# Attention, routing and experts in one kernel: the last 512 queries in two halves, a shorter way to the experts, and a deeper expert loop

## The edit

The last 512 queries become two iterations of 256. In these a tile of 128x512 holds two heads of 256 queries. An iteration's routing is spread anew over the next one's units where that one is short, and the last iteration adds its bias unit by unit. The first three rows of each expert are loaded back from `by_rank` before the last rows are sent; products with 0/1 matrices add those of the last 256 tokens and pick the tails from them. Idle products are put into waits of TensorE. The loop of experts runs the first product one chunk further ahead, and the second product has the hidden rows as its weights, so its result comes out with tokens on the partitions and is not turned. At the end VectorE adds the two results of the second and third quarter of the tokens.

```diff
-UNITS = B * (S // HALF) * NG
+ITS = [(0, 0, 4), (0, 4, 4), (1, 8, 4), (1, 12, 2), (1, 14, 2)]
+UNITS = ITERS * ITER_UNITS
+TILES = [(u, c, j) for u in range(UNITS) for c in range(KC) for j in range(ITS[u // ITER_UNITS][2])]
...
             for c in range(NE):
+                if c == 2:
+                    sp.wait_ge(rows_sent, 2 * LAST_TOKENS * 16)
+                    sp.dma_start(heads_old[:], by_rank.rearrange("(e r) d -> e r d", e=NE)[:, 0:TAIL, :]
+                                 ).then_inc(heads_loaded, 16)
...
+                if it == LAST:
+                    pool.wait_ge(heads_loaded, 16)
                 for k in range(2):
-                    for t in range(it * ST, (it + 1) * ST):
+                    for t in range(first, first + nt):
                         pool.indirect_dma_start(out=by_rank, in_=pay[k][:, t, :], in_offset=None,
...
+                for i in range(2 if nt < ST else 1):
+                    for j in range(GROUP):
+                        tile = TILES[STARTS[g] + j][2]
+                        hh = tile + 2 * i
+                        last = nc.tensor.matmul(GROUPS[g % BUFS][:, j, i * nt * P:(i + 1) * nt * P],
+                                                k_set[b][rows, pair, c * P:(c + 1) * P],
+                                                q_all[rows, pair, tok:tok + nt * P], start=True, stop=True)
...
-            turn_y(last_it)
-            route_logits(last_it)
-            route_ranks(last_it)
+            pe.wait_ge(var_ready, 2 * LAST + 1)
+            keep_clock_up(5)
+            turn_y(LAST)
+            route_logits(LAST)
+            pe.wait_ge(logits_read, ITERS)
+            keep_clock_up(5)
+            route_ranks(LAST)
...
+            nc.tensor.matmul(SLOTS[5][0:NH, 0:ROWF], ident[0:NH, 0:NH], heads_old[:], start=True, stop=False)
             for k in range(2):
-                for t in range(NT):
-                    last = nc.tensor.matmul(SLOTS[4][0:NP, 0:ROWF], tail_hit[:, k, t, :], pay[k][:, t, :],
+                for t in range(LAST_TILES):
+                    last = nc.tensor.matmul(SLOTS[5][0:NH, 0:ROWF], head_hit[:, k, t, :], pay[k][:, LAST_TOKENS + t, :],
...
+            nc.tensor.matmul(SLOTS[4][0:NP, 0:ROWF], head_sel[0:NH, :], heads[:], start=True, stop=True).then_inc(tails_ready, 1)
+            pe.wait_ge(tails_copied, 1)
+            keep_clock_up(6)
+            pe.wait_ge(rows_sent, 2 * NT * 16)
+            keep_clock_up(6)
             pe.wait_ge(tails_sent, 16)
-            keep_clock_up(8)
+            keep_clock_up(12)
             turn_rows(0)
+            keep_clock_up(2)
             first_product(0)
+            turn_rows(1)
             for c in range(NE - 1):
-                turn_rows(c + 1)
-                second_product(c, SLOTS[4], ALL_ROWS)
                 first_product(c + 1)
-                pe.wait_ge(y_copied, c + 1)
-                if c > 0:
-                    pe.wait_ge(y_ready, c)
-                turn_out(c, SLOTS[5], range(BLOCK))
+                if c + 2 < NE:
+                    turn_rows(c + 2)
+                pe.wait_ge(w2_loaded[c % 2], 16 * (c // 2 + 1))
+                pe.wait_ge(gelu_done, (c + 1) * FC)
+                if c >= 2:
+                    pe.wait_ge(y_ready, c - 1)
+                for t in range(BLOCK):
+                    last = second_product(c, SLOTS[4 + c % 2], t)
+                last.then_inc(chunk_done, 1)
...
-                    last = nc.tensor.matmul(slot, w2_g[c % 2][:, f, :], h_t[c % 2][:, f, cols],
+                    last = nc.tensor.matmul(slot[:, t * P:(t + 1) * P], h_t[c % 2][:, f, t * P:(t + 1) * P],
+                                            w2_g[c % 2][:, f, :], start=(f == 0), stop=(f == FC - 1))
...
+                if it >= 0 and u % ITER_UNITS == 0:
+                    center(it)
+                    if short:
+                        copy_unit(u)
+                    first_norm(it)
+                    if short:
+                        take_unit(u)
+                    else:
+                        second_norm(it)
+                        read_unit(u)
...
+            for q in ADDED:
+                dve.wait_ge(slots_loaded[q], 16)
+                tiles = slice(ST * q, ST * (q + 1))
+                nc.vector.tensor_tensor(slots[:, tiles, 0:E], slots[:, tiles, 0:E], slots[:, tiles, E:2 * E], ALU.add
+                                        ).then_inc(y_added, 1)
```

More of the change, by code:

```diff
@@ L44 @@
 KC = S // P
-UNITS = B * (S // HALF) * NG
+ST = HALF // P
+ITS = [(0, 0, 4), (0, 4, 4), (1, 8, 4), (1, 12, 2), (1, 14, 2)]
+ITERS = len(ITS)
 ITER_UNITS = NG
-ITERS = UNITS // ITER_UNITS
-ST = HALF // P
+UNITS = ITERS * ITER_UNITS
+LAST = ITERS - 1
+LAST_TOKENS, LAST_TILES = ITS[LAST][1:]
 VW = 16
@@ L58 @@
 NP = (NE - 1) * TAIL
+NH = NE * TAIL
 SAFE = 36.0
-CONST_STEPS = 24
+CONST_STEPS = 26
 SPLITS = {1: (1, 0), 2: (1, 1), 4: (0, 0), 5: (0, 1)}
-TILES = UNITS * KC * GH
+TILES = [(u, c, j) for u in range(UNITS) for c in range(KC) for j in range(ITS[u // ITER_UNITS][2])]
+CHUNK_AT = [n for n, (_, _, j) in enumerate(TILES) if j == 0]
 GROUP = 2
 BUFS = 3
-STARTS = list(range(0, TILES, GROUP))
+STARTS = list(range(0, len(TILES), GROUP))
 NGROUPS = len(STARTS)
-ENDS = STARTS[1:] + [TILES]
 RING = 16
 VALUES = [[] for _ in range(NGROUPS)]
-for m in range(TILES // GH):
-    VALUES[(GH * (m + 1) - 1) // GROUP].append(m)
+for m, at in enumerate(CHUNK_AT):
+    VALUES[(at + ITS[m // KC // ITER_UNITS][2] - 1) // GROUP].append(m)
 def build(nc, x_rows, x_t, w_qkv_t, bias_toeplitz, bias_last, gamma, beta, wr_t, w1, w2, out):
@@ L167, in build @@
         tail_to = sb("tail_to", [P, 1], I32)
-        tail_hit = sb("tail_hit", [P, 2, NT, NP])
+        head_slot = sb("head_slot", [P, NH])
+        head_hit = sb("head_hit", [P, 2, LAST_TILES, NH])
+        heads_old = sb("heads_old", [NH, ROWF])
+        heads = sb("heads", [NH, ROWF])
+        head_at = sb("head_at", [P, NE])
+        head_t = sb("head_t", [P, 2, NE])
+        head_pos = sb("head_pos", [P, 2])
+        head_ok = sb("head_ok", [P, 1])
+        head_sel = sb("head_sel", [P, NP])
         tail_rows = sb("tail_rows", [NP, ROWF])
@@ L266, in build @@
         slots_known = sem("slots_known")
-        w_loaded = [sem(f"w_loaded{i}") for i in range(2)]
+        w1_loaded = [sem(f"w1_loaded{i}") for i in range(2)]
+        w2_loaded = [sem(f"w2_loaded{i}") for i in range(2)]
         chunk_done = sem("chunk_done")
@@ L281, in build @@
         hits_known = sem("hits_known")
+        heads_loaded = sem("heads_loaded")
+        heads_ready = sem("heads_ready")
+        heads_copied = sem("heads_copied")
+        sel_known = sem("sel_known")
+        y_added = sem("y_added")
         tails_ready = sem("tails_ready")
@@ L483, in inverse_roots @@
                 nc.gpsimd.tensor_tensor(rstd[:, 0:n], var_eps[:, 0:n], expo[:, 0:n], ALU.pow).then_inc(rstd_ready, 1)
-            for it in range(ITERS):
+            for it, (_, first, nt) in enumerate(ITS):
                 for k in range(2):
@@ L488, in _ @@
                     settle(pool)
-                    inverse_roots(ST)
+                    inverse_roots(nt)
                 pool.wait_ge(x1_ready, it + 1)
                 settle(pool)
-                tiles = slice(it * ST, (it + 1) * ST)
+                tiles = slice(first, first + nt)
                 nc.gpsimd.tensor_copy(pay[1][:, tiles, 0:E], pay[0][:, tiles, 0:E]).then_inc(pay_copied, 1)
@@ L543, in _ @@
                     scatter(c, range(BLOCK))
-            for i in range(2):
-                pool.wait_ge(y_ready, NE + i)
+            for t in range(BLOCK):
+                pool.wait_ge(y_ready, NE + t)
                 settle(pool)
-                scatter(NE - 1, range(BLOCK // 2 * i, BLOCK // 2 * (i + 1)))
+                scatter(NE - 1, [t])
             for r in range(4):
@@ L670, in score_group @@
             def score_group(g):
[L671 to L679, removed]
-                        pe.wait_ge(k_loaded[b][1], 96)
[L681 to L684, removed]
+                for j in range(GROUP):
+                    u, c, tile = TILES[STARTS[g] + j]
+                    b, first, nt = ITS[u // ITER_UNITS]
+                    half, grp = first % KC // ST, u % NG
+                    if c == 0 and tile == 0 and grp == 0:
+                        pe.wait_ge(q_loaded[b][half], 96 + 32 * b)
+                        if first % KC == 0:
+                            pe.wait_ge(k_loaded[b][0], 96)
+                    if first % KC == 0 and grp == 0 and c == KC // 2 and tile == 0:
+                        pe.wait_ge(k_loaded[b][1], 96)
+                for i in range(2 if nt < ST else 1):
+                    for j in range(GROUP):
+                        tile = TILES[STARTS[g] + j][2]
+                        hh = tile + 2 * i
+                        pair, rows = 2 * grp + hh // 2, slice(hh % 2 * HROWS, (hh % 2 + 1) * HROWS)
+                        tok = first % KC * P
```

(186 more changed lines are left out.)

195 lines of the change are left out of this document (78 added, 117 removed).

## The program it belongs to

```python
# x: (2, 1024, 128), 16 heads of 8; all float32
attn = softmax(q @ k.T * 128**-0.5) + rel_bias        # the bias is added behind the softmax
x = layernorm(x + (layernorm(attn @ v) * gamma + beta))
logits = x @ Wr.T                                      # 2048 tokens, 8 experts
topk_vals, topk_idx = top_k(logits, 2); w = softmax(topk_vals)
sort_idx = argsort(topk_idx.reshape(-1)); rev = sort_idx // 2
chunks = x.reshape(2048, 128)[rev].reshape(8, 512, 128)   # sorted rows, cut into 8 equal chunks
h = gelu(einsum('ecd,edf->ecf', chunks, W1))              # d 128, f 512
eo = einsum('ecf,efd->ecd', h, W2).reshape(4096, 128)
x = layernorm(x + zeros.at[rev].add(eo * w.reshape(-1)[sort_idx, None]))
```

## Where the time went without the edit

| | before |
|---|---|
| median of 3 runs | 397.68 us (395.74 to 398.1) |
| the profiled execution: time, span of the trace | 397.5 us, 395.8 us |
| busy: TensorE, ScalarE, VectorE, GpSimd | 342.3, 273.1, 127.6, 113.9 us |
| exponentials of 128x1024 | 256, busy 236.7 us together |
| TensorE's granted clock, as a share, 262 to 285 us / 300 to 307 us / 307 to 362 us | 0.63 / 0.61 / 1.00 |

### Profiler output for the unedited kernel

The page is one execution under the profiler, slowest core; times in us unless marked ns, Lnnn a source line. Parts: engine busy times, 40 slices in busy tenths (PEclk is TensorE's granted clock), DMA queues, the critical chain, the costliest instruction groups (busy, mean ns, idle before and its releaser), DMA issues.

```text
span 395.8 us, 5709 instructions
## 1 busy us (share of the span) xinstructions
PE 342.3 (86%) x2237; PEld 117.2 (30%) x2237; DVE 127.6 (32%) x445; ACT 273.1 (69%) x327; POOL 113.9 (29%) x153
## 2 busy tenths in 40 slices
PE   7789999999999999999999999943567999999570
PEld 4322223222222122222212222212443444545230
DVE  4835014336434116232106232135400323232132
ACT  3579999999999999999999999932012223322013
POOL 9002330301101601101602101503641166655522
PEclk9989999999999999999999999995595999999997
DMA  4675469940030115000100000100112234430153
GB/s 144 180 236 130 118 229 381 331 110 0 2 84 2 54 51 145 0 2 7 49 0 2 2 0 8 47 0 2 34 27 77 80 113 140 147 109 33 50 209 107
DMA packets 21593, 34.07 MB, mean 86 GB/s; under 512 B 2677, under 2 KB 15452, under 8 KB 21436
## 3 DMA queue, kind: packets, MB, share of 16 engines
q1 hardware_dynamic: 15948, 16.62, 14.5%
q0 software_dynamic: 5184, 16.34, 12.3%
q10 hardware_dynamic: 432, 0.72, 0.6%
HBM read 13.11 MB, written 14.27 MB: 69 GB/s over the span
## 4 chain that ended last, share of the span: by engine, by line
PE 42%; ACT 41%; DVE 6%; DMA 4%; issue 3%; POOL 2%; POOLq 0%; DVEq 0%; ACTq 0%; SPq 0%
ACT probs L609 40%; PE bank L692 10%; PE s L886 8%; PE s L892 6%; PE s L683 5%; PE s L907 2%; PE s L945 2%; POOL by_slot L531 1%; PE bank L724 1%; PE bank L753 1%; DVE qk_max L970 1%; PE bank L710 1%; DMA v_aug<-by_slot 1%; DMA xt_sb<-in_x_t 1%; PE s L654 1%
## 5 line engine op out<-in xcount | busy, mean ns | idle before, releaser
L609 ACT ACTIVATE probs<-s 128x1024 f32<-128x1024 f32 x256 | 236.7, 1182 | 6.8 <-PE s L683 5.0
L692 PE MATMUL bank<-probs,v_aug 128*16 128x512 f32 x1024 | 135.7, 602 | 2.0 <-ACT probs L609 0.9
L500 POOL DMA_INDIRECT by_rank<-pay,row_idx x32 | 31.5, 985 | 86.8 <-DVE pay L1163 78.3
L630 ACT ACTIVATE probs<-s 128x512 f32<-128x512 f32 x32 | 19.1, 597 | 50.2 <-PE s L886 50.2
L683 PE MATMUL s<-q_all,toep 64*128 64x512 bf16 x256 | 45.6, 385 | 4.5
L683 PE MATMUL s<-q_all,k_all 64*128 64x512 bf16 x256 | 43.2, 387 | 3.5 <-ACT probs L609 1.1
L531 POOL DMA_INDIRECT by_slot<-xt_sb,meta_to x32 | 30.8, 964 | 23.8 <-DVE xt_sb L1252 16.2
L886 PE MATMUL s<-xt_sb,w_g 128*128 128x512 f32 x64 | 31.4, 637 | 0.9 <-DVE xt_sb L1245 0.9
L892 PE MATMUL s<-probs,w_g 128*128 128x512 f32 (+1 forms) x72 | 29.5, 554 | 0.5 <-ACT probs L630 0.5
L692 PEld LDWEIGHTS bank<-probs,v_aug 128*16 128x16 f32 x1024 | 16.9, 94 | 42.2 <-issue 38.9
L683 PEld LDWEIGHTS s<-q_all,toep 64*128 64x128 bf16 x256 | 11.0, 93 | 60.2 <-ACT probs L609 56.5
(11 more groups left out here) (179 smaller groups left out, 296.8 us busy)
## 6 DMA issues: line engine op xcount, KB each, us to landing
by_rank<-xg POOLq DMA_DIRECT2D x1, 8580.0 KB, 28.1
w_g<-in_w SPq DMA_DIRECT2D x16, 256.0 KB, 3.0
q_all<-part SPq DMA_DIRECT2D x24, 128.0 KB, 5.3
toep<-in_bias_toeplitz SPq DMA_DIRECT2D x1, 2048.0 KB, 9.6
v_aug<-by_slot SPq DMA_DIRECT2D x4, 512.0 KB, 5.4
k_all<-part SPq DMA_DIRECT2D x12, 128.0 KB, 2.4
toep<-part SPq DMA_DIRECT2D x12, 128.0 KB, 2.8
xb<-in_x_rows POOLq DMA_DIRECT2D x1, 1024.0 KB, 7.4
```

The lines of the kernel that those rows point to most:

```text
L500: pool.indirect_dma_start(out=by_rank, in_=pay[k][:, t, :], in_offset=None, out_offset=bass.IndirectOffsetOnAxis(ap=row_idx[:, k, t:t + 1] ...
L609: nc.scalar.activation(probs[:, at:at + size, :], held[:, 0:size, :], ACT.Exp, scale=SCALE).then_inc(probs_ready, 1)
L630: nc.scalar.activation(h_t[c % 2][:, f, :], SLOTS[f], ACT.Gelu).then_inc(gelu_done, 1)
L692: last = nc.tensor.matmul(bank[OW * hh:OW * hh + VW, u % 2, :], v_aug[:, b * KC + c, h * VW:(h + 1) * VW], probs[:, (GH * m + hh) % RING, ...
```

## Expected

ScalarE's exponentials were taken to set the pace until 261 us, then one chain through routing, sends, experts and output; 397.7 - 6 (routing) - 7.5 (sends) - 2.5 (clock) - 3 (loop) + 2 (attention) = 380.7; predicted 381 us, between 375 and 388.

## Measured

Change in run time: -2.8%.

The changed kernel takes 386.19 us (median of 4 runs, 385.43 to 387.08) against 397.14 us (the kernel before, with a fourth run): a ratio of 0.9715, 95% interval 0.9681 to 0.9749. The ratios of the experiments are to 12 other runs of the kernel before, median 397.9 us. One run of the kernel before (492.27 us) and one with the last 512 queries left whole (1076.11 us) were slow ones, and every median, ratio and interval here is of fast runs alone. The profiled execution spans 385.1 us; that of before 395.8 us.

What follows compares the result with a forecast made beforehand.

Steps and rivals of the forecast that it cites:

- the lone chain behind attention: After ScalarE's exponentials, from 261 us: normalising and routing the last 512 tokens, sending their rows, experts and output set the pace.
- Routing: From the last value products to the last weight of the rows: 17 us to an estimated 11, a gain of 6.
- the expert loop: Loop of experts: 0.44 us of transposes leaves each 7.83 us chunk, to about 7.4; over seven chunks a gain of 3 us.
- nearly the limit: Loop of experts: GpSimd, with five indirect transfers per chunk, comes close to setting the pace at about 7.4 us a chunk.
- the sum: Whole kernel: 397.7 - 6 - 7.5 - 2.5 - 3 + 2 = 380.7 us.
- Sends: From the weights to the first gather, 16.7 us: four sends instead of eight, about 9 us; gain 7.5.
- Clock: First expert's eight products, 6.29 us at a granted clock of 0.61: idle products keep it up, gain 2.5 to 3 us.
- Attention: Short iterations: half-width score products and value passes, denser routing work on a nearly full TensorE; 2 us given back.
- TensorE starving ScalarE by 3 us in each of the eight short units: Rival in the short iterations: TensorE waits for VectorE, 24 us lost, time 403; slower by over 1% given 0.03.
- The end: Behind the last eight scatters: VectorE's two additions relieve TensorE but delay VectorE's own statistics; net effect nothing.

## Review

### Why the time came inside the range and one step of the prediction failed

The time forecast was 381 us, between 375 and 388; 386.19 us was measured, so 11 of the 17 us forecast came. The main cause of the gain was called rightly: the lone chain behind attention became shorter. Cutting the last 512 tokens in two left half the tokens to route and half the rows to send when attention ends. Routing fell from 16.0 to 11.2 us and the stretch of the sends from 16.5 to 8.8 us, 12.5 us together, more than the 10.7 us by which the span fell. With the 512 queries left whole and all else of the change kept, the kernel took 394.07 us: the split is worth about 8 us of the 11, the rest of the change by itself about 3.

**The step that failed: the expert loop.** The forecast took the 0.44 us of transposes off a chunk of 7.83 us and said 3 us less. From the first product's end to the load of the results it became 1.55 us more (68.3 to 69.85). The count of TensorE's work was right: a chunk needs 7.44 us of it. GpSimd, with five indirect transfers per chunk, was called "nearly the limit", which is right as a count of its work; what was missed is order. GpSimd runs its program in order, and from the fifth gather on each stands there behind the four scatters of a chunk weighted before. With the first product run ahead by one more chunk, TensorE wants the gathered rows a step sooner, ahead of a second product, while the scatters wait as ever for a second product. So a ring closed: weighting, four scatters, gather, 4.37 us to land, transposes, second product, weighting; 16.73 us for two chunks, where TensorE alone needs 14.9 and the loop of before took 15.65. With the metadata and the gather moved ahead of the scatters, and nothing else changed, the stalls vanished, a chunk took 7.44 us, that stretch shrank to 66.3 us, 3.5 us less, and the kernel took 381.34 us (of the 6.0 us between the two traces, 2.9 lie ahead of the last 512 queries, where nothing was changed). With the loop of before put back into the changed kernel it took 384.69 us. So 2.0 of the 3 us forecast for the loop were there (68.3 to 66.3), and the order of GpSimd's program hid them. That the reordered kernel came out at the forecast 381 us does not bear out the sum: other terms were off too, and its start was faster by 2.9 us.

**Sends: right, 7.7 us for 7.5.** Eight indirect sends became four, and the rows that are sent twice (the tails) were found by products over the last tokens alone instead of over all 32 row tiles. Each send costs GpSimd 0.96 us and 0.30 us between sends, and the tails are now ready before the last send is issued. Four sends fewer gave 5.05 us; the shorter way of the tails gave the rest, 2.7 us, as it did with the 512 queries left whole (16.5 to 13.85 us). By the Trainium skill's page "DMA: Bandwidth & Descriptors", section "SWDGE vs HWDGE vs iDMA", a core of GpSimd computes the descriptors of such transfers in software; the trace agrees, with 0.96 us of GpSimd for each send and the sends one after another.

**Routing: right in kind, 4.8 us for 6.** Work per token nearly halved (an update of the rows went from 1.14 to 0.62 us), but short steps did not (the copy of the logits from 0.19 to 0.17 us), and one wait is new: the logits are ready at 271.41 us and copied at 272.17, since VectorE's program has an instruction ahead of the copy that waits for GpSimd. Before, the logits came later than that instruction.

**Clock: right in the traces, 3.2 us for 2.5 to 3.** Idle products, whose result nobody reads, were to keep TensorE's clock up for the first expert. Without the added ones the first expert's eight products took 6.20 us at a granted clock of 0.60; with them 3.67 us at 1.00. That is one execution of each kernel: two of the four runs without them, at 385.5 and 385.98 us, were as fast as those with them, and why is open. Those put into the routing brought nothing (11.21 us with, 10.97 without). By the Trainium skill's page "TensorE: Matmul & The Clock Gate", Part 1, the gate knows two rates, 1.2 and 2.4 GHz; the traces agree, with a granted clock of 0.50 in one stretch of the changed kernel (364 to 368 us) and 1.00 in another (290 to 294 us).

**Attention: right, 2.7 us lost for 2.** In the two iterations of 256 queries TensorE is busy in 61.42 of 61.60 us, and the last 512 queries take 61.6 us instead of 58.9; left whole they took 59.0. The rival that would have made the kernel slower, TensorE starving ScalarE by 3 us in each of the eight short units, did not come: the eight together lost 2.7 us.

**The end: 0.5 us for nothing.** The forecast was that VectorE's additions of the two results of a token, in place of products on TensorE, neither gain nor lose. TensorE, now done earlier, has nothing to do from 358.1 to 363.7 us and comes back at a granted clock of 0.50 for the last sums; before, it had nothing to do for 3.1 us and the clock was 1.00 in that place. With the loop of before put back it was idle for 3.3 us, the clock 0.93, and the end took 20.9 us instead of 21.5. Whether the additions alone gain or cost was not tried.

### What to carry to other kernels

When a pipeline is made deeper, write down for every queue that runs in order what stands ahead of the new, earlier need: busy time below the period is not enough when a ring runs through the queue. Put the fetch for the next stage ahead of the stores of this one. Work behind the last large stage is worth shortening by cutting that stage's last piece smaller, as long as what the cut costs in the stage, here 2.6 us, stays below what it saves behind it, here 9.45 in routing and sends.

### What the runs showed of the hardware

A product in float32 with 128 moving columns and new weights for each cost no more per column than one with 512: 32 of them took 3.57 us, eight of 512 columns 3.52. With matrices of 128x16 as weights this was not so: eight products of 512 columns took 0.98 us, of 256 columns 0.56, not 0.49, and with score products cut the same way that was enough to make TensorE the slowest engine. A gather issued between scatters on GpSimd's queue, the last one 2.2 us before it and four right behind it, took 4.37 us from issue to landing; the first gather, with only another gather behind it, 3.41 us in the kernel with the gathers ahead of the scatters. Which of the neighbours made it longer was not tried.
